# Transposed adjacency tiles kept in device memory and read back by the last two of four graph layers; in the queue each store follows the load of the next natural tile

### What does this kernel compute?

```python
h = relu(layernorm(x)); x = x + GRU(relu((adj @ h) @ W_msg.T + b_msg), h)
h = relu(layernorm(x)); H = h @ weight.T; C = alpha_src[None, :] + alpha_dst[:, None]
tau = adj.T * exp(max(0.2 * C, C)); x = x + (adj.T * (tau / tau.sum(1))) @ H
h = relu(layernorm(x)); A = adj + I; x = x + relu((d[:, None] * A * d[None, :]) @ h @ weight)   # d = A.sum(1) ** -0.5
h = relu(layernorm(x)); XW = mobius_matvec(W, h); gamma = 2 / max(1 - sum(XW * XW), EPS)
num = A3 @ (gamma * XW); den = clamp_abs(A3 @ (gamma - 1))          # A3 = adj
m = mobius_scalar_mul(0.5, num / den); y = mobius_scalar_mul(rowsum, m); x = x + expmap0(relu(logmap0(y)))
```

### What does the change do?

While L0 runs, each transposed tile is also assembled as plain fp32 in `t_out` (two tiles): POOL adds `t_hi` and `t_lo` for three blocks of four, ACT copies the fourth from PSUM. The tile is stored to the buffer `kept` in device memory in two halves, by the same queue that loads: the queue first issues the load that refills the ring slot, then both half stores of the tile that left it. L2 and L3 load their tiles from `kept` and have no transposes. ACT and DVE make `t_hi` and `t_lo` from the ring for two blocks at a time, with a second set of buffers, and the sum over 32 blocks is made in two PSUM accumulators, joined on DVE. In L3 the denominators become matmuls of `q_all` with the ring tile, 32 columns wide, four to a tile, as L1 has them. The scalar tail of L3 is reordered (`row_sgn`, `row_abs`; the relu is applied on the sign before the scalars are known), and some steps of the L2 tail stand at other blocks.

```diff
         src_lo = sb("src_lo", [P, BLOCKS, D], F32R)
         t_hi = sb("t_hi", [P, LAG, C], F32R)
         t_lo = sb("t_lo", [P, LAG, C], F32R)
+        with nc.sbuf_tensor("t_out", [P, 2, B, C], F32) as t_out:
+            pass
+        t_hi2 = sb("t_hi2", [P, LAG, C], F32R)
+        t_lo2 = sb("t_lo2", [P, LAG, C], F32R)
+        kept = nc.dram_tensor("kept", [GROUPS * TILES * P, B * C], F32, kind="Internal").ap()
         nat_a = sb("nat_a", [P, BLOCKS, D])
...
+            def store(g, k, half):
+
+                n = g * TILES + k
+                sp.wait_ge(half_made[half], 2 * (n + 1))
+                sp.dma_start(kept_tile(g, k)[:, 2 * half:2 * half + 2, :],
+                             t_out[:, k % 2, 2 * half:2 * half + 2, :]).then_inc(kept_out[2 * (k % 2) + half], 16)
+
             def body(p, g, first):
                 for k in range(TILES):
                     s, wrap = k % SLOTS, k < SLOTS
-
+                    storing = p == L0 and not (first and wrap) or p == L1 and first and wrap
+                    at = (g, k - SLOTS) if k >= SLOTS else ((GROUPS if p == L1 else g) - 1, k + SLOTS)
                     q = p - 1 if first and wrap else p
                     done = (TILES * GROUPS if first and wrap else TILES * g) + k - SLOTS + 1
                     if q == L0:
                         sp.wait_ge(hi_ready, done * B)
-                    elif q in AGG:
-                        sp.wait_ge(t_ready, (AGG[q] * TILES * GROUPS + done) * B)
+                    elif q == L2:
+                        sp.wait_ge(lo_ready, (TILES * GROUPS + done) * B)
+                    elif q == L3:
+                        sp.wait_ge(den_mm, GROUPS * TILES + done)
                     elif q == L1:
                         sp.wait_ge(p_made, done * B)
                         sp.wait_ge(pool_p_made, done * B)
                         if p == L1 and not (isinstance(g, int) and g == GROUPS - 1 and not wrap):
                             sp.wait_ge(row_summed, done * B)
-                    row, col = (k, g) if p == L1 else (g, k)
-                    tile = adj[bass.ds(row * C, C), bass.ds(col * C, C)]
-                    sp.dma_start(ring[:, s, :, :], tile.rearrange("(b p) c -> p b c", p=P)).then_inc(adj_in[s], 16)
+                    if p == L2 and first and k == 0:
+                        for out_half in kept_out:
+                            sp.wait_ge(out_half, 16 * GROUPS * TILES // 2)
+                    if p in (L2, L3):
+                        sp.dma_start(ring[:, s, :, :], kept_tile(g, k)).then_inc(adj_in[s], 16)
+                    else:
+                        row, col = (k, g) if p == L1 else (g, k)
+                        tile = adj[bass.ds(row * C, C), bass.ds(col * C, C)]
+                        sp.dma_start(ring[:, s, :, :], tile.rearrange("(b p) c -> p b c", p=P)).then_inc(adj_in[s], 16)
+                    if storing:
+                        store(*at, 0)
+                        store(*at, 1)
                     if p == L0 and first and k < GROUPS // 2:
 
                         for b in range(2 * k + 1, min(2 * k + 3, GROUPS)):
@@ -319,7 +325,7 @@
...
+            def stored_body(p, g, first):
+
+                for jb in range(BLOCKS):
+                    if first:
+                        TAILS[p - 1](GROUPS - 1, jb)
+                    else:
+                        TAILS[p](g - 1, jb)
+                    if p == L2 and jb == (20 if first else 7):
+                        pe.wait_ge(self_ready, g + 1)
+                        transpose4(e1, lambda b: tmp[:, b, :]).then_inc(self_ps, 1)
+                    if jb == 0 and not (p == L2 and first):
+                        pe.wait_ge(half_free, (AGG[p] - 1) * GROUPS + g)
+                    if jb == PAIRS and not (p == L2 and first):
+                        pe.wait_ge(acc_free, p * GROUPS + g)
+                    if jb % 2 == 0:
+                        pe.wait_ge(lo_ready, (AGG[p] * GROUPS + g) * BLOCKS + jb + 2)
+                    if first and jb % B == 0:
+                        pe.wait_ge(src_ready, AGG[p] * GROUPS + jb // B + 1)
+                    acc = acc_a if jb < PAIRS else acc_b
+                    start, stop = jb % PAIRS == 0, jb % PAIRS == PAIRS - 1
+                    hi, lo = pair(t_hi2, t_hi, jb // 2)[:, jb % 2, :], pair(t_lo2, t_lo, jb // 2)[:, jb % 2, :]
+                    nc.tensor.matmul(acc[:, :], src_hi[:, jb, :], hi, start=start, stop=False)
+                    nc.tensor.matmul(acc[:, :], src_lo[:, jb, :], hi, start=False, stop=False)
+                    mm = nc.tensor.matmul(acc[:, :], src_hi[:, jb, :], lo, start=False, stop=stop)
+                    if jb % 2:
+                        mm.then_inc(pair_done, 1)
+                    if p == L3 and jb % B == B - 1:
+                        k = jb // B
+                        if k == 0:
+                            pe.wait_ge(den_free, GROUPS + g)
+                        if first:
+                            pe.wait_ge(q_ready, k + 1)
+                        for q in range(B):
+                            j = k * B + q
+                            last = nc.tensor.matmul(den_ps[32 * q:32 * q + 32, :], q_all[:, j:j + 1].to_broadcast([P, 32]),
+                                                    ring[:, k % SLOTS, q, :], start=k == 0, stop=k == TILES - 1)
+                        last.then_inc(den_mm, 1)
 
...
+                        else:
+                            act.wait_ge(pair_done, ((AGG[p] - 1) * GROUPS + g) * PAIRS + h - 3)
...
+                    k, n = jb // B, g * TILES + jb // B
+                    act.wait_ge(t_ready, g * BLOCKS + jb + 1)
+                    if jb % B == B - 1:
+                        if not (first and k < 2):
+                            act.wait_ge(kept_out[2 * (k % 2) + 1], 16 * (g * (TILES // 2) + k // 2))
+                        nc.scalar.activation(t_out[:, k % 2, B - 1, :], t_ps[jb % LAG][:, :], ACT.Copy).then_inc(half_made[1], 1)
+                    elif not (first and k < 1):
+                        act.wait_ge(half_made[jb % B // 2], 2 * (n - 1) + 1 + (jb % B > 0))
                     nc.scalar.activation(t_hi[:, jb % LAG, :], t_ps[jb % LAG][:, :], ACT.Copy).then_inc(hi_ready, 1)
...
-                    if p == L3 and jb in POOL_DEN:
-                        i = POOL_DEN.index(jb)
-                        if first and i == 0:
-                            act.wait_ge(q_ready, GROUPS - 1)
-                        if first and jb == min(u for u in POOL_DEN if u >= BLOCKS - B):
-                            act.wait_ge(q_ready, GROUPS)
-                        if not (first and i < DBUFS):
-                            act.wait_ge(pool_den_added, g * len(POOL_DEN) + i + 1 - DBUFS)
-                        nc.scalar.activation(den_scaled[:, i % DBUFS, :], t_ps[jb % LAG][:, :], ACT.Copy,
-                                             scale=q_all[:, jb:jb + 1]).then_inc(den_scaled_ready, 1)
...
+            def last_half(p, e):
+                n = (AGG[p] - 1) * GROUPS + e + 1
+                dve.wait_ge(pair_done, n * PAIRS)
+                dve.wait_ge(half_free, n)
+                nc.vector.tensor_tensor(agg_t[:, :], acc_b[:, :], half_t[:, :], ALU.add).then_inc(acc_free, 1)
...
+            def first_half(p, g):
+                n = (AGG[p] - 1) * GROUPS + g
+                dve.wait_ge(pair_done, n * PAIRS + PAIRS // 2)
+                if p == L2:
+                    dve.wait_ge(self_t, g + 1)
+                    nc.vector.tensor_tensor(half_t[:, :], acc_a[:, :], pre_t[:, :], ALU.add).then_inc(half_free, 1)
+                else:
+                    nc.vector.tensor_copy(half_t[:, :], acc_a[:, :]).then_inc(half_free, 1)
...
+                    if jb % 2 == 0:
+                        h = jb // 2
+                        dve.wait_ge(hi_ready, (AGG[p] * GROUPS + g) * BLOCKS + jb + 2)
+                        nc.vector.tensor_tensor(pair(t_lo2, t_lo, h), ring_pair(h), pair(t_hi2, t_hi, h).bitcast(F32),
+                                                ALU.subtract).then_inc(lo_ready, 2)
...
-                    if p == L3 and jb in VECTOR_DEN:
-                        i = VECTOR_DEN.index(jb)
-                        q = q_all[:, jb:jb + 1]
-                        acc = den2_acc[:, i % 2, :]
-                        if first and i == 0:
-                            dve.wait_ge(q_ready, GROUPS - 1)
-                        if first and jb == min(u for u in VECTOR_DEN if u >= BLOCKS - B):
-                            dve.wait_ge(q_ready, GROUPS)
-                        if i < 2:
-                            nc.vector.tensor_scalar(acc, t_ps[jb % LAG][:, :], q, None, ALU.mult)
-                        else:
-                            dve.wait_ge(lo_ready, (AGG[p] * GROUPS + g) * BLOCKS + VECTOR_DEN[i - 2] + 1)
-                            nc.vector.scalar_tensor_tensor(acc, t_ps[jb % LAG][:, :], q, acc, ALU.mult, ALU.add)
...
+            def whole(g, jb):
+
+                k = jb // B
```

(96 more changed lines are left out.)

241 lines of the change are left out of this document (123 added, 118 removed).

### Where does the old version spend its time?

The page is one execution under the profiler, slowest core; times in us unless marked ns, Lnnn a source line. Parts: engine busy times, 40 slices in busy tenths (PEclk is TensorE's granted clock), DMA queues, the critical chain, the costliest instruction groups (busy, mean ns, idle before and its releaser), DMA issues.

```text
span 1424.5 us, 24968 instructions
## 1 busy us (share of the span) xinstructions
PE 1332.2 (94%) x7212; PEld 955.0 (67%) x7212; DVE 1076.8 (76%) x1850; ACT 839.9 (59%) x1917; POOL 519.5 (36%) x907
## 2 busy tenths in 40 slices
PE   5999999999999999999999999999989888898882
PEld 4887778777733333333378888888868777787771
DVE  6666567655799999999656666666678888888882
ACT  3655555555656655553166666666766666676662
POOL 3200000000023333335833333334576565555664
PEclk9999999999999999999999999999999999999996
DMA  8555565555556666666566666666646555655530
GB/s 284 177 178 180 174 193 187 183 173 177 177 178 213 228 213 228 212 220 218 177 207 209 211 216 219 210 216 218 211 148 208 173 195 177 213 184 182 187 117 15
DMA packets 146258, 273.71 MB, mean 192 GB/s; under 512 B 5680, under 2 KB 15152, under 8 KB 146224
## 3 DMA queue, kind: packets, MB, share of 16 engines
q1 hardware_dynamic: 139392, 270.55, 59.1%
q10 hardware_dynamic: 6832, 2.76, 0.7%
HBM read 271.19 MB, written 2.10 MB: 192 GB/s over the span
## 4 chain that ended last, share of the span: by engine, by line
PE 30%; POOLq 10%; issue 6%; DVE 3%; POOL 2%; ACT 1%; DVEq 0%; ACTq 0%
PE t_ps L436 10%; POOLq L875 10%; PE acc_ps L368 6%; PE acc_ps L370 5%; PE acc_ps L369 5%; DVE t_lo L821 1%; ACT t_hi L639 1%; DVE h_new L764 1%; PE e L276 1%; POOL src_lo L895 1%; PE acc_ps L389 1%; PE e L353 1%; PE e L352 0%; DVE den_acc L820 0%; PE e L341 0%
## 5 line engine op out<-in xcount | busy, mean ns | idle before, releaser
L821 DVE TENSOR_TENSOR t_lo<-t_ps,t_hi 128x512 fp32r<-128x512 f32 x768 | 513.5, 686 | 258.1 <-ACT t_hi L639 254.7
L639 ACT ACTIVATE t_hi<-t_ps 128x512 fp32r<-128x512 f32 x768 | 448.9, 597 | 291.1 <-PE t_ps L436 288.0
L436 PE MATMUL t_ps<-ident,ring 128*128 128x128 f32 x3072 | 469.7, 277 | 8.5 <-DMA ring<-in_adj_dram 8.5
L436 PEld LDWEIGHTS t_ps<-ident,ring 128*128 128x128 f32 x3072 | 390.7, 143 | 113.3 <-issue 13.6
L368 PE MATMUL acc_ps<-t_hi,src_hi 128*128 128x512 f32 x768 | 386.5, 503 | 43.8 <-DVE t_lo L821 38.6
L370 PE MATMUL acc_ps<-t_lo,src_hi 128*128 128x512 f32 x768 | 307.1, 400 | 0.0
L369 PE MATMUL acc_ps<-t_hi,src_lo 128*128 128x512 f32 x768 | 306.6, 399 | 0.0
L389 PE MATMUL acc_ps<-att_p,nat_a 128*128 128x512 f32 x512 | 239.4, 606 | 7.8 <-POOL att_p L1056 5.5
L389 PEld LDWEIGHTS acc_ps<-att_p,nat_a 128*128 128x128 f32 x512 | 91.1, 189 | 149.4 <-issue 128.8
L368 PEld LDWEIGHTS acc_ps<-t_hi,src_hi 128*128 128x128 f32 x768 | 149.0, 194 | 61.2 <-DVE t_lo L821 53.5
L370 PEld LDWEIGHTS acc_ps<-t_lo,src_hi 128*128 128x128 f32 x768 | 147.1, 192 | 36.0
(11 more groups left out here) (161 smaller groups left out, 1122.0 us busy)
## 6 DMA issues: line engine op xcount, KB each, us to landing
ring<-in_adj_dram SPq DMA_DIRECT2D x256, 1024.0 KB, 5.4
x_all<-in_x_dram SPq DMA_DIRECT2D x8, 256.0 KB, 8.7
out_dram<-x_new ACTq DMA_DIRECT2D x8, 256.0 KB, 2.6
w_nat<-in_L_gnn_W_ih_dram ACTq DMA_DIRECT2D x1, 192.0 KB, 5.0
w_nat<-in_L_gnn_W_hh_dram ACTq DMA_DIRECT2D x1, 192.0 KB, 6.8
w_nat<-in_L_gnn_W_msg_dram ACTq DMA_DIRECT2D x1, 64.0 KB, 3.5
w_nat<-in_L_gnn_weight_dram ACTq DMA_DIRECT2D x1, 64.0 KB, 7.3
w_gcn_s<-in_L_gnn_weight_dram ACTq DMA_DIRECT2D x1, 64.0 KB, 5.5
```

The source lines that it names most:

```text
L436: last = nc.tensor.transpose(t_ps[jb % LAG][:, b * P:(b + 1) * P], ring[:, (jb // B) % SLOTS, b, (jb % B) * P:(jb % B + 1) * P], ident[:, :])
L639: nc.scalar.activation(t_hi[:, jb % LAG, :], t_ps[jb % LAG][:, :], ACT.Copy).then_inc(hi_ready, 1)
L821: nc.vector.tensor_tensor(t_lo[:, jb % LAG, :], t_ps[jb % LAG][:, :], t_hi[:, jb % LAG, :].bitcast(F32), ALU.subtract).then_inc(lo_ready, 1)
```

### How fast was the old version?

| | |
|---|---|
| time, median of 3 | 1427.65 us (1427.62 to 1427.75) |
| profiled execution, span | 1424.5 us |
| busy PE / DVE / ACT / POOL | 1332.2 / 1076.8 / 839.9 / 519.5 us |
| first instruction that makes `att_w` (L1) | 384.8 us |
| last denominator matmul of L1 starts | 707.7 us |
| last subtraction to `src_lo` for L3 | 1071.5 us |
| last product with `src_lo` starts | 1395.7 us |
| L0, 200 to 350 us: PE, DVE, ACT, POOL busy; DMA | 150.00, 92.65, 79.83, 3.63 us; 183 GB/s at share 0.58 |
| L1, 500 to 600 us | 100.00, 99.50, 57.68, 35.43 us; 217 GB/s at 0.66 |
| L2, 900 to 1000 us | 99.99, 66.92, 64.76, 32.30 us; 212 GB/s at 0.67 |
| L3, 1200 to 1300 us | 90.57, 86.27, 67.97, 58.83 us; 179 GB/s at 0.56 |

### What happened to the run time?

The edit cost 1.5% of the run time.

The change made the kernel slower by 1.5%: 1448.63 us (median of 4, 1441.05 to 1452.41) against 1427.63 us before (median of 4), a ratio of 1.0147 with a 95% interval of 1.0133 to 1.0162. The profiled execution has a span of 1450.5 us against 1424.5 us. I forecast 1250 us.

A forecast was written before the change was run, and what follows sets the result against it. Transfers were to bound the first layer, PE the fourth, with PE, DMA and DVE close in the third; layers and end summed 415 + 324 + 220 + 268 + 28 = 1255 us, put at 1250, range 1210 to 1300.

The forecast's parts named there:

- Removing the transposes frees PE: After the first layer: transposes of 2 x 256 blocks go, about 180 us less PE time.
- The 5 us that I took off for their longer packets: Whole kernel: kept tiles can travel in longer packets, so the likeliest time was put at 1250 us against the 1255 us sum.
- The third layer takes 220 us because PE, DMA and DVE each need 190 to 209 us: Third layer: PE 200 us, DMA 209 us, DVE near 190 us, all close, so 220 us taken.
- the tail as 24 us of PE: Third layer: tails estimated at 24 us, added to 177 us of products, give PE 200 us.
- POOL's chain of scalars only matters in the first group of the fourth layer, 11 us: Fourth layer: 11 us added because the third layer's last long POOL chain must fit a shorter first group.
- The fourth layer takes 268 us because PE is the limit with the denominator matmuls: Fourth layer: denominators move to PE, 177 + 68 + 12 = 257 us, plus 11 us.
- The first layer takes 415 us because the transfers double: First layer: 67.1 MB of loads gain equal stores; 134.2 MB at 321 GB/s want 418 us, 415 taken against 384.
- the 1.3 us additions on POOL fit: First layer: 192 POOL additions near 1.3 us each fit within the 415 us.
- The strongest way to a slower kernel: First layer: stores and loads block each other in one queue, 620 us instead of 415, ending at 1455; any slowdown 0.03.

### Why was the prediction wrong?

The change made the kernel slower by 21 us (1448.63 against 1427.63 us), where I had forecast 1250 us and a range of 1210 to 1300 us. The main cause is that the tails of the last two layers (the small steps that finish one group while the next one is multiplied) no longer fit beside the pipe that splits and multiplies the stored tiles, ACT, DVE and PE behind each other. With the tails left out, the third layer takes 197.2 us and the fourth 249.7 us, and the whole kernel 1221.26 us. With them they take 321.5 and 331.6 us, 124 and 82 us more. In the kernel before, the third layer's tail cost an estimated 26 us (314.9 us less 256 blocks of 1.13 us). So the last two layers together gave back only 35 us (688.0 to 652.9 us) where I had forecast 200 us, and the first layer, 63 us longer where I had forecast 30 us, turned that into a loss.

**Removing the transposes frees PE: right, and it was worth more than I reckoned.** Products start 0.23 us apart in the changed kernel, a block's three in 0.69 us. I had priced a block before the change by four transposes of 0.35 us together and three products of 0.23 us and written 1.14 us; these add to 1.04 us. The trace has 1.13 us from block to block, because the first product behind the transposes took 0.32 us. So the transposes were worth some 0.44 us a block, an estimated 225 us in all and not 180 us, which the sums of the layers don't use. Without the tails the third layer ran with PE at 99.97 us in 100 and DMA at a share of 0.99, in 197 us. The sum for PE (177 us of products) and for DMA (209 us) was near, the latter too high because the kept tiles moved at 374 GB/s, where I had reckoned with 321. The 5 us that I took off for their longer packets didn't show in the changed kernel: with the last two layers loading the adjacency itself, 2 KB contiguous instead of 8 KB, the third layer took 321.4 us, the same.

**The third layer takes 220 us because PE, DMA and DVE each need 190 to 209 us: wrong, the step that failed most (322 us).** I added up the work of each engine, with the tail as 24 us of PE, and took the largest sums as the pace. The tail isn't only work but a chain of hand-overs, small results that one engine makes and another waits for, and the change turned the order of the engines around. Before, PE made the transposes and ACT worked behind it, so a PE job of the tail was finished when ACT came to it: the waits of the third layer before show no wait of ACT for such a job. After, ACT makes the first step of each pair and PE the last. The tail's reads kept nearly the old distance (ACT reads at block 16 what PE makes at 15; before, 15 and 14), so ACT has to wait until a pair that it has just made has gone through DVE and PE. Three such waits stand in each group, 4 to 5 us each on average: 85.5 us in 250 us of the third layer (800 to 1050 us). PE is idle there for 60.5 us until DVE has made `t_lo`, up to 3.4 us at a time, and the granted clock of the stretches from 800 to 1100 us is 0.90 to 0.95, where it was 1.00 from 750 to 1000 us before. The Trainium skill, on the page PSUM — Partial Sum Buffer, section "Engine vs sequencer instructions", says that the queues of ScalarE, VectorE and GpSimd are strict FIFO; the trace agrees, with ACT's next `t_hi` at 1067.86 us, behind a wait of 4.53 us for PE.

Taking ACT's steps later by 1 to 5 blocks and one PE product by 2, with no work changed, brought the third layer from 321.5 to 297.7 us and the kernel to 1429.12 us. Five kernels whose third layer was left alone took 318.7 to 332.5 us in it, so the 24 us are clear of that spread, but not by much.

**POOL's chain of scalars only matters in the first group of the fourth layer, 11 us: wrong.** Cut to one operation for each hand-over in the tails of the last two layers, the chains gave back 27 us in the third layer and 28 us in the fourth, and brought the whole to 1382.75 us. POOL's small operations had risen from 199 to 441 ns on average, beside DVE's subtractions of pairs, which now have both inputs in SBUF and last 1.24 us; what this slowing alone costs the layer no run separated from the chain's length. With short chains and ACT's later steps together the third layer took 252.9 us, 69 us less, where the two edits alone gave 27 and 24 us: each hides part of the other. The remaining 56 us above the 197 us without tails are the tail's own work on PE, ACT and DVE, for which I had 24 us, and the waits that are left; I didn't separate them.

**The fourth layer takes 268 us because PE is the limit with the denominator matmuls: wrong in size (330 us).** The price of PE's work was right. Without the tail that layer took 249.7 us with PE full, against 257 us summed. The tail adds 82 us, of which cutting POOL's chain short gave back 28 us. The rest has the same kind of waits in the trace (21.6 us of ACT for PE's transposes, 12.2 us for the denominators and 28.9 us for POOL between 1120 and 1380 us), but no run moved them, so their share is argued and not shown.

**The first layer takes 415 us because the transfers double: wrong in size and in part of its reason (447.6 us).** I had one limit, the traffic at 321 GB/s, 418 us, and had left out that the first store was only issued at 21.7 us; and I had written that the 1.3 us additions on POOL fit. They are a second limit. Without the stores the layer took 439.0 us, with additions 4 columns wide 434.9 us, with neither 387.7 us (384.8 us before the change). So each limit alone costs about 50 us, and both together 60; equal kernels differed by up to 12 us in this layer. How the additions hurt shows in DVE's operations with SBUF inputs (first layer, 100 to 350 us, before and after):

```profile
L702 DVE SCALAR_TENSOR_TENSOR msg_t<-z_t,msg_t 128x512 f32<-128x512 f32 x5 | 3.5, 692 | 0.2
...
L700 DVE TENSOR_TENSOR msg_t<-nat_b,n_t 128x512 f32<-128x512 f32 x5 | 3.4, 681 | 0.0
```

```profile
L756 DVE SCALAR_TENSOR_TENSOR msg_t<-z_t,msg_t 128x512 f32<-128x512 f32 x5 | 8.3, 1658 | 0.2
L754 DVE TENSOR_TENSOR msg_t<-nat_b,n_t 128x512 f32<-128x512 f32 x5 | 6.9, 1382 | 0.0
```

With the additions 4 columns wide they were back at 698 and 681 ns. They stand in the GRU's chain, which PE waits for: 21.9 us for DVE's `h_new` and `n_t` between 100 and 350 us, none in the kernel before. How much of the 50 us comes from these and how much from `t_hi` being released later wasn't separated.

**The strongest way to a slower kernel, stores and loads that block each other in the queue until the first layer takes 620 us: it didn't happen.** With the stores issued ahead of the load the first layer took 439.8 us, with the load first 442.8 to 454.4 us in five profiles. The kernel came out slower in another way, which I had not named.

### What carries over to other kernels?

When a change turns around which engine leads the pipe, every small hand-over written for the old order has to be placed anew. My reading, which one move of 1 to 5 blocks bears out in part (24 us of 321.5 us), is that an engine that now leads should read the answers of the last engine in the pipe about as many blocks later as it runs ahead. Count such hand-overs for a group and price each at the latency of the pipe (here over 4 us), not at its work of 0.6 us. A sum of work for each engine came out only in the kernel without tails (197.2 us). And where two limits of nearly the same height are added at once, taking away one shows almost nothing, so test them together.

### What did the runs show of the hardware?

- POOL and DVE slowed each other down where DVE had two SBUF inputs: POOL's 128x4 operations went from 199 to 441 ns beside the 1.24 us subtractions, one of DVE's 128x512 ones from 692 to 1658 ns beside POOL's 1.31 us additions. DVE's `t_lo` with one input in PSUM kept 686 ns beside the same additions.
- Loads of kept tiles, 8 KB contiguous in each partition, moved 374 GB/s at a DMA share of 0.99 in the kernel without the tails. Loads and stores of the first layer moved 323 GB/s at 0.97 with the small additions.
- In the pipe of pairs, a PE that had been idle for 3.42 us started its next products 0.43 us apart instead of 0.23, at a granted clock of 0.50; without tails the same layer had a granted clock of 1.00.
